# A graph kernel's one-hot rows, made as a product of two short one-hots

**Profiler page.** One profiled execution on the slowest core, in us unless ns is written; L12 is line 12 of the kernel. 1 busy time (PEld: TensorE's weight loads), 2 busy tenths in 40 slices (PEclk: granted clock), 3 DMA queues, 4 the chain that ended last, 5 costly groups with the idle time before them and its releaser, 6 DMA issues.

```text
span 699.0 us, 8918 instructions
## 1 busy us (share of the span) xinstructions
PE 633.2 (91%) x3065; PEld 476.3 (68%) x3065; DVE 383.1 (55%) x1043; ACT 324.0 (46%) x557; POOL 261.3 (37%) x348
## 2 busy tenths in 40 slices
PE   3569888888899999999999999989999989999992
PEld 3445555555585587788778877867888868778861
DVE  4699999999966742332642223561332453244446
ACT  3446666666643443444444334433443443344342
POOL 6000000000012056566446655535676536556610
PEclk9579999999999999999999999999999999999997
DMA  5023333333300000000000000000000000000002
GB/s 162 23 59 83 83 87 89 87 87 87 86 25 0 0 1 1 0 1 0 1 1 1 0 1 0 1 0 1 1 0 1 1 0 1 1 0 1 0 21 74
DMA packets 37710, 18.71 MB, mean 27 GB/s; under 512 B 4588, under 2 KB 37482, under 8 KB 37662
## 3 DMA queue, kind: packets, MB, share of 16 engines
q1 hardware_dynamic: 35304, 16.70, 9.2%
q0 software_dynamic: 416, 0.83, 0.4%
q10 hardware_dynamic: 1942, 0.55, 0.3%
HBM read 2.96 MB, written 1.60 MB: 7 GB/s over the span
## 4 chain that ended last, share of the span: by engine, by line
PE 66%; DVE 28%; ACT 3%; issue 2%; DMA 1%; POOL 0%; DVEq 0%; ACTq 0%
PE PS L665 37%; DVE hot_row L1083 15%; PE PS L645 8%; PE PS L646 8%; DVE hot_key L1078 6%; PE PS L653 4%; PE PS L652 4%; PE PS L516 3%; PE PS L588 2%; ACT ring L872 1%; DVE parts L970 1%; DVE hT L1127 1%; DVE pre_n L1123 1%; DVE pre_n L1111 1%; ACT cand L865 1%
## 5 line engine op out<-in xcount | busy, mean ns | idle before, releaser
L480 POOL CAST ring<-A 128x896 fp32r<-128x896 uint8 (+4 forms) x324 | 249.9, 810 | 399.3 <-PE PS L665 207.9
L665 PE MATMUL PS<-ring,parts 128*128 128x448 f32 x1372 | 301.4, 374 | 1.9 <-ACT ring L872 1.9
L665 PEld LDWEIGHTS PS<-ring,parts 128*128 128x128 f32 x1372 | 254.3, 188 | 31.2 <-issue 11.8
L1111 DVE SCALAR_TENSOR_TENSOR pre_n<-PS,small,gate_r 128x448 f32<-128x448 f32 x35 | 23.9, 683 | 232.9 <-PE PS L653 232.7
L1083 DVE TENSOR_SCALAR hot_row<-iota_row,rowT,valT 128x132 bf16<-128x132 bf16 x492 | 119.3, 314 | 0.0
L872 ACT ACTIVATE ring<-A 128x896 fp32r<-128x896 uint8 (+4 forms) x144 | 106.1, 776 | 0.1
L579 PE MATMUL PS<-hot_row,hot_key 128*128 128x132 bf16 x588 | 72.7, 237 | 25.9 <-DVE hot_row L1083 25.3
L579 PEld LDWEIGHTS PS<-hot_row,hot_key 128*128 128x128 bf16 x588 | 45.8, 132 | 72.1 <-ACT stage L815 47.5
L855 ACT ACTIVATE gate_r<-PS,small 128x448 f32<-128x448 f32 x35 | 22.2, 634 | 155.4 <-PE PS L646 155.4
L588 PE MATMUL PS<-spread,parts 128*128 128x448 f32 x294 | 83.8, 396 | 0.0
L826 ACT ACTIVATE spread<-A 128x1056 fp32r<-128x1056 uint8 (+1 forms) x75 | 70.3, 943 | 2.5 <-DMA A<-stage 2.5
(11 more groups left out here) (113 smaller groups left out, 437.0 us busy)
## 6 DMA issues: line engine op xcount, KB each, us to landing
A<-stage SPq DMA_DIRECT2D x200, 66.0 KB, 2.5
y<-in_x SPq DMA_DIRECT2D x4, 384.0 KB, 5.0
out<-y SPq DMA_DIRECT2D x4, 192.0 KB, 2.4
out<-y SPq DMA_DIRECT2D x3, 256.0 KB, 2.3
w_raw<-in_L_gnn_W_ih ACTq DMA_DIRECT2D x1, 192.0 KB, 3.8
w_raw<-in_L_gnn_W_hh ACTq DMA_DIRECT2D x1, 192.0 KB, 5.3
w_raw<-in_L_gnn_W_msg ACTq DMA_DIRECT2D x1, 64.0 KB, 2.1
bmsg<-in_L_gnn_b_msg ACTq DMA_DIRECT2D x1, 64.0 KB, 4.8
```

The source lines that it names most:

```text
L480: last = nc.gpsimd.tensor_copy(to, data)
L665: mm = pe.matmul(PS[:, AGG_BANKS[(t * LEGS + b) % 2], 0:LW], parts[:, k, part, :], ring[:, SLOT_OF[at_piece] % SLOTS, k % 2, :], start=(k ...
```

**Old kernel.**

- median of 3 runs: 702.73 us (701.65 to 703.63)
- the profiled execution: 700.98 us
- its span, first to last instruction: 699.0 us
- mean granted TensorE clock: 0.971 of 2.4 GHz
- busy: PE, DVE, ACT, POOL: 633.2, 383.1, 324.0, 261.3 us

**Reference program.**

```python
def step(h, _):
    messages = h[dst] @ W_msg.T + b_msg
    agg = segment_sum(messages, src, num_segments=3125)
    gi, gh = agg @ W_ih.T + b_ih, h @ W_hh.T + b_hh
    r = sigmoid(i_r + h_r); z = sigmoid(i_z + h_z)      # i_*, h_*: thirds of gi, gh
    n = tanh(i_n + r * h_n)
    return (1 - z) * n + z * h
out = layernorm(x + h after five steps)
```

**Change tried.** A column from 0 to 131 is written as 22 times a high part (0 to 5) plus a low part (0 to 21). A one-hot of 132 is then the product of a one-hot of 6 and a one-hot of 22. For a whole tile at a time, three instructions make both short one-hots and multiply the high one by the value. For a pair, one instruction multiplies them, with the five columns as its outermost dimension, and replaces the five of L1083. The high one-hot, `highT`, `lowT` and `valT` hold each number twice (`DUP`), so that the innermost two elements of every operand lie side by side.

In the preparation VectorE makes one number more (low and high for column) and lets the conversion to integers round the plane; ScalarE turns that back to f32 before the transposes. `valT`, `lowT` and `highT` are bf16 and ordered by pair. The key is transposed into two banks, of which ScalarE copies one and VectorE the other. TensorE waits once per pair for the one-hots, not once per group. Some buffers move in SBUF, and the flag's sum moves to another bank. The diff, without the declarations of semaphores and a few assertions:

```diff
+
+HIGH, LOW = 6, 22
+DUP = 2
...
+KEY_BANKS = (6, 0)
...
-ROWS_BANK, SUM_BANK = 0, 6
+ROWS_BANK, SUM_BANK = 0, 3
...
-        iota_row = counting.next("iota_row", [P, CW], BF16)[:, :]
+        iota_high = counting.next("iota_high", [P, HIGH, DUP], BF16)[:, :, :]
+        iota_low = counting.next("iota_low", [P, LOW], BF16)[:, :]
...
+        hot_high = counting.next("hot_high", [P, 2, PT * COLS, HIGH, DUP], BF16)
+        hot_low = counting.next("hot_low", [P, 2, PT * COLS, LOW], BF16)
...
-        rowT = counting.next("rowT", [P, COLS * PAIRS], F32)
-        valT = counting.next("valT", [P, COLS * PAIRS], F32)
+        highT = counting.next("highT", [P, PAIRS * COLS, DUP], BF16)
+        lowT = counting.next("lowT", [P, PAIRS * COLS, DUP], BF16)
+        valT = counting.next("valT", [P, PAIRS * COLS, DUP], BF16)
...
+        AT_FIRST = apart.offset
...
-        AT_FIRST_MSG = apart.offset
-        msg32_first = apart.next("msg32_first", [P, 2, 2, H], F32)
...
+        msg32_first = at("msg32_first", [P, 2, 2, H], F32, AT_FIRST)
+        closing = Row(AT_FIRST)
...
-        prep = Row(KT * WORDS * 4 - 32 * 1024)
...
+        prep = Row(KT * WORDS * 4 - 40 * 1024)
...
+        whole_plane = prep.next("whole_plane", [P, SIDES, WIN], I32)
+        line = prep.next("line", [P, SIDES, WIN], I32)
...
-        column = prep.next("column", [P, SIDES, WIN], F32)
+        low = prep.next("low", [P, SIDES, WIN], F32)
+        high = prep.next("high", [P, SIDES, WIN], F32)
...
-            nc.gpsimd.iota(iota_row, pattern=[[1, CW]], base=0, channel_multiplier=0,
+            nc.gpsimd.iota(iota_high.rearrange("p a d -> p (a d)"), pattern=[[1, HIGH], [0, DUP]], base=0,
+                           channel_multiplier=0, allow_small_or_imprecise_dtypes=True)
+            nc.gpsimd.iota(iota_low, pattern=[[1, LOW]], base=0, channel_multiplier=0,
                            allow_small_or_imprecise_dtypes=True)
...
-            for i, slots in enumerate((plane, column, key)):
-                pe.wait_ge(slots_made, i + 1)
-                for c in range(COLS):
+            for i, slots in enumerate((plane, low, high, key)):
+                if i == PLANE_AT:
+                    pe.wait_ge(planes_kept, 1)
+                else:
+                    pe.wait_ge(slots_made, i)
+                if i == KEY_AT:
+                    pe.wait_ge(slots_kept, PLANE_AT + 1)
+
+                for bank, c in (tuple((SLOT_BANKS[i], c) for c in range(COLS)) if i < KEY_AT else
+                                tuple((KEY_BANKS[side], c) for side in range(SIDES) for c in COLS_OF[side])):
                     edges = slots[0:PAIRS, :, :].rearrange("p s w -> p (s w)")[:, c * P:(c + 1) * P]
-                    mm = pe.transpose(PS[:, SLOT_BANKS[i], c * PAIRS:(c + 1) * PAIRS], edges, ident[0:PAIRS, 0:PAIRS])
+                    mm = pe.transpose(PS[:, bank, c * PAIRS:(c + 1) * PAIRS], edges, ident[0:PAIRS, 0:PAIRS])
                 mm.then_inc(slots_turned, 1)
+            pe.wait_ge(x_kept, 3)
@@ -573,8 +597,8 @@
                 def count(p):
                     if p >= 2:
                         pe.wait_ge(count_kept, p - 1)
+                    pe.wait_ge(hots_ready, p + 1)
                     for side in sides(p):
-                        pe.wait_ge(hots_ready, hots(p, side))
...
-
-            act.wait_ge(slots_turned, 1)
-            nc.scalar.activation(valT[:, :], PS[:, SLOT_BANKS[0], 0:COLS * PAIRS], ACT.Exp, scale=LOG_256).then_inc(slots_kept, 1)
-            act.wait_ge(slots_turned, 2)
-            nc.scalar.activation(rowT[:, :], PS[:, SLOT_BANKS[1], 0:COLS * PAIRS], ACT.Copy).then_inc(slots_kept, 1)
+            act.wait_ge(planes_made, 1)
+            nc.scalar.activation(plane[0:PAIRS, :, :], whole_plane[0:PAIRS, :, :], ACT.Copy).then_inc(planes_kept, 1)
+
+            def turned(bank):
+
+                return PS[:, bank, 0:COLS * PAIRS].rearrange("p (c n) -> p n c", c=COLS)
+
+            def twice(i):
+                return turned(SLOT_BANKS[i]).unsqueeze(3).to_broadcast([P, PAIRS, COLS, DUP])
+
+            def by_pair(kept):
+                return kept[:, :, :].rearrange("p (n c) d -> p n c d", c=COLS)
+
+
+            act.wait_ge(slots_turned, PLANE_AT + 1)
+            nc.scalar.activation(by_pair(valT), twice(PLANE_AT), ACT.Exp, scale=LOG_256).then_inc(slots_kept, 1)
+            act.wait_ge(slots_turned, LOW_AT + 1)
+            nc.scalar.activation(by_pair(lowT), twice(LOW_AT), ACT.Copy).then_inc(slots_kept, 1)
+            act.wait_ge(slots_turned, HIGH_AT + 1)
+            nc.scalar.activation(by_pair(highT), twice(HIGH_AT), ACT.Copy).then_inc(slots_kept, 1)
...
             act.wait_ge(consts_made, 3)
-            act.wait_ge(slots_made, 3)
+            act.wait_ge(slots_made, KEY_AT)
             nc.scalar.activation(apart_key[0:PAIRS, :, :], key[0:PAIRS, :, :], ACT.Abs, bias=key_mid[0:PAIRS, :]).then_inc(distance_made, 1)
-            act.wait_ge(keys_zeroed, 1)
-            act.wait_ge(slots_turned, 3)
-            turned = PS[:, SLOT_BANKS[2], 0:COLS * PAIRS].rearrange("p (c n) -> p c n", c=COLS)
-            for s in range(SIDES):
-                full, half = 4 * s, slice(s * HALF, (s + 1) * HALF)
-                nc.scalar.activation(keyT[:, :, full:full + 2].rearrange("p n c -> p c n"), turned[:, 3 * s:3 * s + 2, :], ACT.Copy)
-                last = nc.scalar.activation(keyT[half, :, 2 + s], turned[half, 2, :], ACT.Copy)
-            last.then_inc(slots_kept, 1)
             act.wait_ge(distance_made, 1)
             nc.scalar.activation(apart_key[0:PAIRS, :, :], apart_key[0:PAIRS, :, :], ACT.Sign, scale=-1.0, bias=key_far[0:PAIRS, :],
                                  accum_out=matched).then_inc(matched_made, 1)
+            act.wait_ge(keys_zeroed, 1)
+            act.wait_ge(slots_turned, KEY_AT + 1)
+            nc.scalar.activation(keyT[:, :, 0:2], turned(KEY_BANKS[0])[:, :, 0:2], ACT.Copy)
+            nc.scalar.activation(keyT[0:HALF, :, 2], turned(KEY_BANKS[0])[0:HALF, :, 2], ACT.Copy).then_inc(slots_kept, 1)
...
             nodes, groups_dst = win_src[0:PAIRS, :, :], win_dst[0:PAIRS, :, :]
-            planes, words, ranges, columns, keys = (t[0:PAIRS, :, :] for t in (plane, word, rng, column, key))
+            planes, words, all_lines, ranges, keys = (t[0:PAIRS, :, :] for t in (whole_plane, word, line, rng, key))
             dve.wait_ge(src_in, 32)
-            link(nc.vector.tensor_scalar(planes, nodes, -(WORDS - 1) / 2, 1.0 / WORDS, ALU.add, ALU.mult))
-            nc.vector.tensor_scalar(planes, planes, ROUND, ROUND, ALU.add, ALU.subtract).then_inc(slots_made, 1)
-            dve.wait_ge(slots_made, 1)
+            nc.vector.tensor_scalar(planes, nodes, -(WORDS - 1) / 2, 1.0 / WORDS, ALU.add, ALU.mult).then_inc(planes_made, 1)
+            dve.wait_ge(planes_made, 1)
             link(nc.vector.scalar_tensor_tensor(out=words, in0=planes, scalar=-float(WORDS), in1=nodes, op0=ALU.mult, op1=ALU.add))
-            link(nc.vector.tensor_scalar(ranges, words, -(CW - 1) / 2, 1.0 / CW, ALU.add, ALU.mult))
-            nc.vector.scalar_tensor_tensor(out=columns, in0=ranges, scalar=-float(CW), in1=words,
+            link(nc.vector.tensor_scalar(all_lines, words, -(LOW - 1) / 2, 1.0 / LOW, ALU.add, ALU.mult))
+            nc.vector.scalar_tensor_tensor(out=low[0:PAIRS, :, :], in0=all_lines, scalar=-float(LOW), in1=words,
+                                           op0=ALU.mult, op1=ALU.add).then_inc(slots_made, 1)
+            link(nc.vector.tensor_scalar(ranges, all_lines, -(HIGH - 1) / 2, 1.0 / HIGH, ALU.add, ALU.mult))
+            nc.vector.scalar_tensor_tensor(out=high[0:PAIRS, :, :], in0=ranges, scalar=-float(HIGH), in1=all_lines,
                                            op0=ALU.mult, op1=ALU.add).then_inc(slots_made, 1)
...
+
+            def pairs_of(k):
+                return slice(k * PT * COLS, (k + 1) * PT * COLS)
+
+            def high_and_low(k):
+
+                nc.vector.tensor_tensor(hot_high[:, k % 2, :, :, :],
+                                        iota_high.unsqueeze(1).to_broadcast([P, PT * COLS, HIGH, DUP]),
+                                        highT[:, pairs_of(k), :].unsqueeze(2).to_broadcast([P, PT * COLS, HIGH, DUP]),
+                                        ALU.is_equal).then_inc(factors_made, 1)
+                nc.vector.tensor_tensor(hot_low[:, k % 2, :, :].rearrange("p n (b d) -> p n b d", d=DUP),
+                                        iota_low.rearrange("p (b d) -> p b d", d=DUP).unsqueeze(1).to_broadcast([P, PT * COLS, LOW // DUP, DUP]),
+                                        lowT[:, pairs_of(k), :].unsqueeze(2).to_broadcast([P, PT * COLS, LOW // DUP, DUP]),
+                                        ALU.is_equal).then_inc(factors_made, 1)
+
+            def high_times_value(k):
+                dve.wait_ge(factors_made, 3 * k + 1)
+                nc.vector.tensor_tensor(hot_high[:, k % 2, :, :, :], hot_high[:, k % 2, :, :, :],
```

(56 more changed lines are left out.)

**Estimate beforehand.** VectorE was taken to bound the counting loop at 1.59 us a pair, then SP's queue at 1.33. 30.0 us gained at the wide products, less 0.5 for preparation: 702.73 - 29.5 = 673.2 us, range 655 to 692.

**After the run.** The edit saved 3.9% of the run time.

The changed kernel takes 674.68 us (median of 5 runs, 674.0 to 678.04), the kernel before 702.73 (701.65 to 703.82): a ratio of 0.961 (0.9583 to 0.9636). 673.2 was forecast, in a range of 655 to 692. The profiled execution took 678.04 us, the longest of the five, with a span of 676.2.

A forecast was written before the change was run, and what follows sets the result against it.

The forecast's parts named there:

- VectorE's pair: Counting loop: `hot_key` 0.46, product 0.40, factors 0.17, together 1.03 us a pair, a saving of 0.56.
- The next bound: Counting loop: SP's queue, issuing two stores a pair at 1.33 us, becomes the pace once VectorE is faster.
- The 0.07 us a pair for slow issues: SP's queue: 111.9 us of issuing is 6.2 more than 177 x 0.597, added to 1.28 us a pair.
- Preparation: Before the loop: the first one-hot, at 27.32 us before, was forecast to come 0.5 us later.
- allowance for handovers: Preparation: handovers put the first one-hot up to 1.2 us after 26.7; of -0.6 to 0.6, 0.5 was added.
- The early pairs: Loop start: pairs 3 to 12, paced by VectorE, gain nine savings of 0.56, 5.0 us.
- The end of counting: After SP's stores: last count at 162.4 us, wide products begin 30.0 us earlier, their 15.02 us stay.
- The total: Whole kernel: -30.0 us at the wide products and +0.5 of preparation, -29.5, giving 673.2 us.
- One sign of being wrong: Clock: TensorE at 0.50 (1.2 GHz) beyond the stretch ending at 54.8 us, where its pair would cost 1.9 us.
- That the queue does not hold: SP's issues shorten when always one is behind; VectorE sets the pace at some 1.1 us, 656.5 us; chance 0.09.
- One element at a time: VectorE's product costs 0.77 us, VectorE stays the bound at 1.40 to 1.53 us a pair, 685 to 697; chance 0.17.
- Slower: VectorE's product costs 1.55 us through repeated reads, its pair 2.18, 55 us lost, 758 us; chance 0.06.

The follow-up runs named there:

- e5: Changed kernel with the product reading the high factor at an innermost step of zero, so no run of two: 684.44 us, ratio 0.9758.
- e1: Changed kernel with the second store of each pair issued by POOL instead of SP: 654.31 us, ratio 0.932.
- e2: Changed kernel with half a `hot_key` more per pair on VectorE from pair 12 on, output unread: 676.14 us.
- e6: Kernel before the change, with only the second store of each pair moved from SP to POOL: 701.8 us, ratio 1.0003.
- e8: e1 with the multiplication of the high one-hot by the value moved from VectorE to POOL: 660.45 us, ratio 0.9428.
- e9: e8 with the high one-hot made a tile earlier in three buffers, and each tile's second-pair store back on SP: 663.2 us, ratio 0.9455.
- e10: e9 with POOL multiplying the high one-hot of the tile after next instead of the next: 665.36 us, ratio 0.9464.
- e3: Changed kernel with each tile's spreads and wide products two pairs later in their lists: 676.32 us.

**Why the prediction was right, point by point.**

*VectorE's pair.* 0.46 + 0.40 + 0.17 = 1.03 us was forecast; 0.47, 0.41 and 0.17 are 1.05. The product was priced by `hot_key`'s row, and e5 shows on which condition: with the run of two.

*The next bound.* SP's queue, at 1.33 us a pair, was forecast; it shows at 1.34. The trace has every store behind its count, and two independent runs carry it: e1 takes half the stores away from SP and gains 20.4 us, e2 adds 24 us to VectorE for 1.5. The way there was as forecast too: spread waits for stores, TensorE for the spread, VectorE for TensorE. e6 shows that it is a bound that the change uncovered, not one that it made. The 0.07 us a pair for slow issues is right by luck in its working: the subtraction takes in some of the 0.04 us between issues, which the 0.64 has already, and leaves out that an issue behind a wait is shorter (0.55 us). The two cancel; the nine slow issues of those 177 are 6.2 us over 0.597 by themselves.

*Preparation.* Mis-sized: 0.5 us later was forecast, 1.0 earlier came. Of these 1.5 us, 1.1 is the allowance for handovers put on top of 26.7, of which nothing came; the first one-hot came at 26.33. The rest is in the path: the `keyT` copies ended at 24.8 us, not 25.6, since two columns are now written side by side, and 200 elements take 0.32 us on ScalarE, where the earlier trace rows had 934 ns for the same count, spaced. The three copies of 1000 elements took 1.00 us each, as taken.

*The early pairs.* Pair 12's count is kept at 49.50, before at 55.88: 6.4 us earlier, where 5.0 less the preparation's 0.5 were forecast. 1.5 of the 1.9 us between is the preparation.

*The end of counting.* With the preparation's 0.5 the sum puts SP's last store for the spread in question at 157.4 and the last count at 162.9. The store was issued at 156.7, still 0.7 ahead. But that issue alone took 1.66 us, so the spread began 3.6 us after its start, not 2.5, and from there to the last count it was 3.4 us, not 3.0: the last count came at 163.7. The products behind it took 15.57 us and not the 15.02 that were to stay; TensorE stood at 1.2 GHz from 162.3 to 165.7. So 29.5 us forecast became 28.2 at the wide products and 27.6 at the first gates.

*The total.* 29.5 us off was forecast; the medians differ by 28.05. The mechanism is the one forecast; that the number is so close is partly luck. Had the preparation come as forecast, some 3 us would be missing, still well inside the range.

*The signs.* One sign of being wrong came, TensorE at 0.50 beyond 54.8 us: four stretches of 3.4 us by 165.7. The three within the loop cost nothing that shows, since SP's issues followed one another without a gap through them.

*The rivals.* That the queue does not hold (656.5) is refuted by the issues: with always one behind, the median is still 0.60 us. But its time is nearly that of e1, which has the second queue that this rival did without. The Trainium skill ("DMA: Bandwidth & Descriptors", Issuing engines are not separate DMA queues) says that issuing from several engines saves only the sequencers' time to start a transfer, and that this is usually small relative to the transfer. The first half is what e1 used. The second holds for one store, 0.6 us of 2.6 to landing, and misleads for 200 of them, which start one behind the other in 139.6 us. One element at a time (685 to 697) is what e5 made, at 684.4. Slower and nothing did not come: a run of equal reads costs VectorE nothing that shows.

**What to carry to other kernels.**

When the engine that sets the pace is made faster, work out every other resource's cost of a round, the issuing queues too, which no busy column counts: here they explained why 0.54 us saved per pair were worth only 0.25. Where a queue's waits have gone and its starts stand at an even pitch, give a part of its issues to an engine that idles; that was worth 20 us more. And count on nothing from arithmetic moved to POOL while VectorE has no gaps: in e8, e9 and e10 it lost. That it pays where VectorE has gaps is not shown.

**What the hardware showed that I had not expected.**

*VectorE and POOL.* An instruction of POOL that reads SBUF and takes 0.61 us took 5.28 beside VectorE's tensor_tensors without a gap (e10). The Trainium skill ("SBUF — State Buffer", Who interferes with whom) says that a VectorE instruction with two inputs in SBUF and a POOL instruction that reads SBUF exclude each other, and, in its summary of rules for kernel authors, that the second to issue waits until the first finishes. The trace agrees on the exclusion, and shows POOL's instruction under way while eleven of VectorE's began, not held up by one alone.

*The clock.* In the profiled execution the granted clock fell to about half, 1.2 GHz, for 3.4 us at a time: at 87, 125, 142 and 162 us, and again at 323, 435 and 548 us, about 112 us apart. Before, one such stretch (461 us) stood outside the preparation and the end, besides that in the earlier trace rows. The row of one of the later ones, and TensorE's first products behind an idle time, one in the loop and one later:

```profile
322.60:326.20 3.60, 3.24 (x10) 2.54 (x11) 1.71 (x5) 1.08 (x3) 0.00 (x0) 0.53 0.00 0
```

```profile
161.50 0.64 PE L612 MATMUL PS<-spread,parts 128*128 128x448 f32 x2 [2.10 <-ACT spread L861]
...
322.96 2.07 PE L532 MATMUL PS<-wT,hT 128*128 128x128 f32 x8 [2.16 <-DVE hT L1204]
```

Shortly before each of these falls TensorE stood idle for about 2 us. In the loop it waited for a late spread, 1.94, 1.79, 1.82 and 2.10 us; later for VectorE's `hT`, 2.16 or 2.17 us once in each step, hence the 112 us. So the full queue had a second effect: of the changed kernels, only those whose ScalarE waits long for stores (this one, e3, e10) have such stretches between 60 us and the end of their loops. The idle time alone does not decide it: two waits for a spread of 1.42 and 1.57 us were followed by none, and before the change only one of three waits of 2.15 us for `hT` was. What else does was not tried. From the first gates to the end of the span the changed kernel took 4.8 us longer than before (676.2 - 179.8 = 496.4 against 699.0 - 207.4 = 491.6), though no line there was changed. Two more stretches at half rate, estimated at half their 3.4 us each, are 3.4 of it. That is most of why this execution gained only 22.8 us in its span, with 27.6 gained at the first gates; the other four runs had a higher mean clock (0.967 to 0.980 against 0.961) and spans of 672.2 to 674.3.

*Issuing.* Of the 160 stores of pairs 12 to 91, eight took 0.71 to 1.66 us to issue in place of 0.60, with nothing else on SP's list; together they are some 5 us, the difference between 1.28 and 1.34 us a pair. What makes them slow is open. POOL's issues of the same pairs in e1 all took 0.53 to 0.54.
